# The way from a gated linear attention to the first cross-attention, taken in half batches

**Profiler page.** One profiled execution on the slowest core, in us unless ns is written; L12 is line 12 of the kernel. 1 busy time (PEld: TensorE's weight loads), 2 busy tenths in 40 slices (PEclk: granted clock), 3 DMA queues, 4 the chain that ended last, 5 costly groups with the idle time before them and its releaser, 6 DMA issues.

```text
span 303.6 us, 5387 instructions
## 1 busy us (share of the span) xinstructions
PE 274.1 (90%) x2068; PEld 211.5 (70%) x2068; DVE 180.6 (59%) x509; ACT 139.2 (46%) x259; POOL 59.1 (19%) x75
## 2 busy tenths in 40 slices
PE   7799996969998889999999999797989888999994
PEld 3489983546655577888878888465655655689994
DVE  3427768685667466376654548866756737934322
ACT  3653013348668445352463284356676824143410
POOL 4008983392000100100000000101100012092000
PEclk9999999989999999999999999997999979999999
DMA  7670006300000000000000002910000000000002
GB/s 244 217 342 0 1 2 174 107 0 0 2 0 3 2 0 0 2 0 3 0 0 2 0 0 72 416 69 2 0 2 2 0 2 1 0 2 0 3 0 69
DMA packets 4089, 13.23 MB, mean 44 GB/s; under 512 B 241, under 2 KB 2320, under 8 KB 3680
## 3 DMA queue, kind: packets, MB, share of 16 engines
q1 hardware_dynamic: 2832, 10.43, 9.0%
q0 software_dynamic: 1232, 2.47, 2.9%
HBM read 12.37 MB, written 0.52 MB: 42 GB/s over the span
## 4 chain that ended last, share of the span: by engine, by line
PE 66%; DVE 11%; ACT 11%; issue 4%; POOL 4%; DMA 2%; SPq 0%; DVEq 0%; ACTq 0%; POOLq 0%
PE banks L1055 57%; PE banks L1280 5%; POOL region_a L312 3%; DMA X<-in_x 2%; PE banks L1073 2%; DVE rowmax L919 2%; DVE stats L653 2%; DVE region_c L927 1%; PE banks L1496 1%; ACT region_a L469 1%; ACT nT L408 1%; ACT region_a L497 1%; ACT region_c L469 1%; ACT L578 1%; DVE X L986 1%
## 5 line engine op out<-in xcount | busy, mean ns | idle before, releaser
L1055 PE MATMUL banks<-region_a 128*128 128x128 f32 (+3 forms) x316 | 43.3, 288 | 2.3 <-ACT region_a L497 1.7
L1055 PEld LDWEIGHTS banks<-region_a 128*128 128x128 f32 x316 | 40.3, 198 | 5.1 <-ACT region_a L497 2.4
L578 ACT ACTIVATE region_a<-banks 128x512 f32<-128x512 f32 x32 | 19.0, 598 | 41.8 <-PE banks L1055 41.7
L971 DVE TENSOR_TENSOR region_a<-banks,region_a 128x512 f32<-128x512 f32 x32 | 21.8, 687 | 23.8 <-ACT region_a L578 23.6
L1280 PE MATMUL banks<-early_sb,region_c 128*103 128x128 f32 (+1 forms) x192 | 30.1, 293 | 6.0 <-ACT region_c L469 2.0
L1280 PEld LDWEIGHTS banks<-early_sb,region_c 128*103 128x103 f32 (+1 forms) x192 | 23.1, 162 | 14.1 <-issue 5.5
L1055 PEld LDWEIGHTS banks<-region_b,region_a 128*128 128x128 f32 x256 | 30.9, 192 | 1.9 <-issue 0.5
L1055 PE MATMUL banks<-region_b,region_a 128*128 128x128 f32 x256 | 31.3, 275 | 0.0
L919 DVE TENSOR_REDUCE rowmax<-banks 128x16 f32<-128x1232 f32 x16 | 23.0, 1439 | 10.3 <-PE banks L1055 10.2
L1055 PE MATMUL banks<-xhi,whi 128*128 128x512 f32 x64 | 27.4, 429 | 1.5 <-DVE region_a L971 1.3
L1055 PE MATMUL banks<-xlo,whi 128*128 128x512 f32 x64 | 25.3, 395 | 0.0
(11 more groups left out here) (167 smaller groups left out, 442.8 us busy)
## 6 DMA issues: line engine op xcount, KB each, us to landing
region_e<-in_ffn SPq DMA_DIRECT2D x1, 4096.0 KB, 12.7
region_b<-in_ffn SPq DMA_DIRECT2D x1, 3072.0 KB, 10.2
whi<-in_ffn POOLq DMA_DIRECT2D x1, 2048.0 KB, 8.9
work_sb<-in_work SPq DMA_DIRECT2D x1, 1257.0 KB, 9.7
X<-in_x SPq DMA_DIRECT2D x2, 256.0 KB, 4.9
out<-X SPq DMA_DIRECT2D x2, 256.0 KB, 2.4
early_sb<-in_early SPq DMA_DIRECT2D x1, 448.5 KB, 3.5
region_a<-in_glamask SPq DMA_DIRECT2D x1, 288.0 KB, 7.2
```

The costliest lines, as they stand in the source:

```text
L578: act.activation(gact[:, u % 2, :], bank[2 * (u % 2)][:, :], ACT.Silu).then_inc(s.act, 1)
L971: dve.tensor_tensor(hid[:, i % 2, c, :], bank[2 * (u % 2) + 1][:, :], gact[:, u % 2, :], ALU.mult).then_inc(s.hid, 1)
L1055: return pe.matmul(o, lhsT=l, rhs=r, start=start, stop=stop, **kw)
```

**Starting point.**

- median of 3 runs: 307.04 us (304.99 to 307.11)
- the profiled execution's own time: 305.79 us
- its span in the profile: 303.6 us
- busy TensorE, weight load: 274.1 us (90%), 211.5 us (70%)
- busy VectorE, ScalarE, GpSimd: 180.6 us (59%), 139.2 us (46%), 59.1 us (19%)
- mean granted TensorE clock: 0.983 of full

**Task.**

```
# _gla: gated linear attention (GLA)
o = gla_scan(q, k, v, g)               # one head of 128
o = o * sigmoid(x @ W_g1.T @ W_g2.T)
mu, var = mean(o, -1), var(o, -1)
o = (o - mu) * rsqrt(var + 1e-5) * ln_w
return o @ W_out.T
...
x = x + _gla(layernorm(x))
x = x + cross_attention(ctx, ctx, layernorm(x), mask)   # 16 heads of 8
x = x + ffn_of_8_experts(layernorm(x))
# second layer: attention, cross-attention, experts, each with its residual
```

**Modification.** Each batch of this stretch is cut in two units of two tiles, with banks and semaphores of their own. The norm behind the GLA is no longer applied to the rows: the gated rows are transposed as they are and multiplied by output weights that were scaled by ln_w and centred beforehand (one more matmul with a matrix of -1/128, one scaling on ScalarE, one addition on VectorE), and 1/sigma multiplies the product where it is added to X. Moments and 1/sigma of that norm go beside the transpose and the matmul. The query is made unit by unit too. Only units 0 and 1 (batch 0) are done ahead of the cross-attention, and its first tile's scores wait for unit 0 alone; the rest of units 1, 2 and 3 is put into the cross-attention's tiles 0 to 4. The masks for the second layer go into tile 3, and GpSimd's second set of value blocks behind them. The second tile's scores use the same four banks as the first's (before, the other four). The fillers fall from 24 to 11 matmuls.

```diff
-LN_X, LN_GLA, LN_X0, LN_F0, LN_ATT, LN_X1, LN_F1, LN_F1E = range(8)
+LN_X, LN_X0, LN_X0E, LN_F0, LN_ATT, LN_X1, LN_F1, LN_F1E = range(8)
 LN_AT = {kb: n for n, kb in enumerate([
-    (LN_X, 0), (LN_X, 1), (LN_GLA, 0), (LN_GLA, 1), (LN_X0, 0), (LN_X0, 1), (LN_F0, 0), (LN_F0, 1),
+    (LN_X, 0), (LN_X, 1), (LN_X0, 0), (LN_X0E, 0), (LN_X0, 1), (LN_X0E, 1), (LN_F0, 0), (LN_F0, 1),
...
+def x0_unit(u):
+    return LN_X0E if u % 2 else LN_X0, u // 2
...
+O_BANK = (1, 3, 5, 6)
+OUT_BANK = (0, 2, 5, 6)
...
-FILL_GLA = (10, 3, 4, 3, 4)
+FILL_GLA = (5, 2, 4)
...
-            for l in range(2):
-                for b in range(B):
-                    key_blocks(l, b)
-                if l:
-                    pool.wait_ge(s.rowm, 1 + B)
-                for b in range(B):
-                    values(l, b)
+            for b in range(B):
+                key_blocks(0, b)
+            for b in range(B):
+                values(0, b)
+            for b in range(B):
+                key_blocks(1, b)
...
+            pool.wait_ge(s.rowm, 1 + B)
+            for b in range(B):
+                values(1, b)
...
+            act.activation(wln[:, :], ea("wout"), ACT.Copy, scale=ea("lnw")).then_inc(s.w_ln, 1)
...
-            for b in range(B):
-                ln_rstd(LN_GLA, b)
-                ln_out(LN_GLA, b, scale=ea("lnw"))
+            def gla_rstd(u):
+                act.wait_ge(s.g_moments, u + 1)
+                act.activation(glogvar[:, 2 * u:2 * u + 2], gmoments[:, 2 * u:2 * u + 2, 1], ACT.Ln, bias=tiny[:, 0:1]).then_inc(s.g_logvar, 1)
+                act.wait_ge(s.g_logvar, u + 1)
+                act.activation(grstd[:, 2 * u:2 * u + 2], glogvar[:, 2 * u:2 * u + 2], ACT.Exp, scale=-0.5).then_inc(s.g_rstd, 1)
+            def gla_turned(u):
+                act.wait_ge(s.og_T, u + 1)
+                act.copy(pair(g1T, u), bank[4][:, 0:2 * P]).then_inc(s.ogT_ready, 1)
+            def query0(u):
+                act.wait_ge(s.q_mm, u + 1)
+                act.activation(qT[:, u // 2, (u % 2) * 2 * P:(u % 2 + 1) * 2 * P], bank[7 if u else 0][:, 0:2 * P], ACT.Identity,
+                               bias=wk("bq0")).then_inc(s.xq_ready, 1)
...
                     if l == 0:
                         if i == 0:
+                            gla_turned(2)
+                            ln_out(LN_X0E, 0)
+                            query0(1)
+                            gla_rstd(2)
+                            gla_turned(3)
+                        if i == 2:
                             ln_out(LN_X0, 1)
+                        if i in (3, 4):
+                            query0(i - 1)
...
+                        if i == 0:
+                            ln_rstd(LN_X0, 1)
+                            gla_rstd(3)
+                        if i == 1:
+                            ln_rstd(LN_X0E, 1)
...
+            for u in range(2):
+                gla_turned(u)
+                gla_rstd(u)
             ln_rstd(LN_X0, 0)
             ln_out(LN_X0, 0)
-            ln_rstd(LN_X0, 1)
-            query(0, 0)
+            ln_rstd(LN_X0E, 0)
+            query0(0)
...
+                    dve.tensor_tensor(woutc[:, :], wln[:, :], bank[2][:, 2 * D:3 * D], ALU.add).then_inc(s.w_c, 1)
...
-            gated(0)
-            dve.wait_ge(s.og_ready, 1)
-            ln_moments(LN_GLA, 0, ogv)
-            gated(1)
-            ln_norm(LN_GLA, 0, ogv)
-            dve.wait_ge(s.og_ready, B)
-            ln_moments(LN_GLA, 1, ogv)
-            ln_norm(LN_GLA, 1, ogv)
...
+            def gated(u):
+                dve.wait_ge(s.o_ready, u + 1)
+                dve.wait_ge(s.gate_ready, u // 2 + 1)
+                dve.tensor_tensor(pair(og, u), bank[O_BANK[u]][:, 0:2 * P], pair(gate, u), ALU.mult).then_inc(s.og_ready, 1)
+            def gla_moments(u):
+                dve.wait_ge(s.og_ready, u + 1)
+                for t in (2 * u, 2 * u + 1):
+                    last = dve.bn_stats(gstats[:, t, :], tile(og, t))
+                last.then_inc(s.g_stats, 1)
+                dve.wait_ge(s.g_stats, u + 1)
+                for t in (2 * u, 2 * u + 1):
+                    last = dve.bn_aggr(gmoments[:, t, :], gstats[:, t, :])
+                last.then_inc(s.g_moments, 1)
+            def add_gla(u):
+                dve.wait_ge(s.p_out, u + 1)
+                dve.wait_ge(s.g_rstd, u + 1)
+                for j in range(2):
+                    t = 2 * u + j
+                    last = dve.scalar_tensor_tensor(out=X[:, t, :], in0=bank[OUT_BANK[u]][:, j * P:(j + 1) * P],
+                                                    scalar=grstd[:, t:t + 1], in1=X[:, t, :], op0=ALU.mult, op1=ALU.add)
+                last.then_inc(s.x_gla, 1)
+            def x0_moments(u):
+                dve.wait_ge(s.x_gla, u + 1)
+                ln_moments(*x0_unit(u), X)
+            for u in range(2):
+                gated(u)
+                gla_moments(u)
             add_gla(0)
-            dve.wait_ge(s.x_gla, 1)
-            ln_moments(LN_X0, 0, X)
+            x0_moments(0)
+            add_gla(1)
             ln_norm(LN_X0, 0, X)
-            add_gla(1)
-            dve.wait_ge(s.x_gla, B)
-            ln_moments(LN_X0, 1, X)
-            ln_norm(LN_X0, 1, X)
+            x0_moments(1)
+            gated(2)
+            ln_norm(LN_X0E, 0, X)
+            gla_moments(2)
+            gated(3)
...
                     if l == 0:
+                        if i == 0:
+                            add_gla(2)
+                            x0_moments(2)
+                            gla_moments(3)
+                        if i == 1:
+                            ln_norm(LN_X0, 1, X)
+                            add_gla(3)
+                            x0_moments(3)
+                        if i == 2:
+                            ln_norm(LN_X0E, 1, X)
+                        if i == 3:
+                            key_masks()
...
+                    last = mm(bank[2][:, 2 * D:3 * D], minus[:, :], wln[:, :])
...
+            def gla_turn(u):
+                pe.wait_ge(s.level_kept, B * LEVELS)
+                pe.wait_ge(s.og_ready, u + 1)
+                if u:
+                    pe.wait_ge(s.ogT_ready, u)
+                for j in range(2):
+                    last = pe.transpose(bank[4][:, j * P:(j + 1) * P], tile(og, 2 * u + j), ident)
+                last.then_inc(s.og_T, 1)
+            def gla_out(u):
+                pe.wait_ge(s.ogT_ready, u + 1)
+                pe.wait_ge(s.state_ready, 3 * B)
+                pe.wait_ge(s.w_c, 1)
+                for j in range(2):
+                    last = mm(bank[OUT_BANK[u]][:, j * P:(j + 1) * P], tile(g1T, 2 * u + j), woutc[:, :])
                 last.then_inc(s.p_out, 1)
+            def query0(u):
+                turned(*x0_unit(u))
+                mm(bank[7 if u else 0][:, 0:2 * P], wk("wq0"), pair(nT, u)).then_inc(s.q_mm, 1)
...
-                if g == 1:
-                    pe.wait_ge(s.nT, LN_AT[LN_X0, 1] + 1)
-                elif g:
-                    pe.wait_ge(s.probs_ready, 1 if g == 2 else g)
-                t, at = i % TPB, score_bank(g)
+                if l == 0 and i % 2 == 0:
...
+                    if l == 0:
                         if i == 0:
+                            ln(LN_X0E, 0)
+                            gla_out(2)
+                            query0(1)
+                            gla_turn(3)
+                            gla_out(3)
+                            warm(FILL_GLA[2], bank[4])
+                        if i == 2:
+                            pe.wait_ge(s.xq_ready, 2)
                             ln(LN_X0, 1)
-                            scores(l, 1)
-                    elif i < NT and (l, i) != (1, 1):
-                        scores(l, i)
...
-            pe.wait_ge(s.x_gla, 1)
-            warm(FILL_GLA[2], bank[4])
+            for u in range(2):
+                gla_rows(u)
+            gla_turn(0)
+            gla_rows(2)
+            gla_out(0)
+            gla_turn(1)
+            gla_rows(3)
+            gla_out(1)
+            pe.wait_ge(s.half_in, 16)
+            warm(FILL_GLA[0], bank[7])
             ln(LN_X0, 0)
-            warm(FILL_GLA[3], bank[4])
-            query(0, 0)
-            pe.wait_ge(s.x_gla, B)
+            warm(FILL_GLA[1], bank[0])
+            query0(0)
+            gla_turn(2)
             pe.wait_ge(s.maskT, 1)
-            warm(FILL_GLA[4], bank[4])
-            pe.wait_ge(s.vb_ready, 2 * B)
+            pe.wait_ge(s.vb_ready, B)
```

More of the change, by code:

```diff
@@ L47, with queries @@
 ASCALE = float(D) ** -0.5
-LN_X, LN_GLA, LN_X0, LN_F0, LN_ATT, LN_X1, LN_F1, LN_F1E = range(8)
+LN_X, LN_X0, LN_X0E, LN_F0, LN_ATT, LN_X1, LN_F1, LN_F1E = range(8)
 LN_AT = {kb: n for n, kb in enumerate([
-    (LN_X, 0), (LN_X, 1), (LN_GLA, 0), (LN_GLA, 1), (LN_X0, 0), (LN_X0, 1), (LN_F0, 0), (LN_F0, 1),
+    (LN_X, 0), (LN_X, 1), (LN_X0, 0), (LN_X0E, 0), (LN_X0, 1), (LN_X0E, 1), (LN_F0, 0), (LN_F0, 1),
```

(138 more changed lines are left out.)

8 lines of the change are left out of this document (2 added, 6 removed).

**Estimate beforehand.** No engine was taken as full: a chain hopping between VectorE, ScalarE and TensorE bounds this stretch. An entrance gain of 7 us, partly lost in tiles 0 to 3, leaves 4 us net: 302.6 us, between 299.8 and 305.2.

**Outcome.** Change in run time: -1.1%.

The kernel with the change took 302.25 us in the median of 4 runs (301.69 to 303.56), the kernel before, beside it, 307.08 us (304.99 to 307.63): a ratio of 0.9887, with a 95% interval of 0.9843 to 0.9931. The profiled execution took 302.23 us, its span is 300.3 us.

The account below looks back on a forecast made before the run.

Parts of the forecast that it names:

- three ways of shortening the entrance: From first gating multiplication to first row maximum, 14.9 us before: three cuts, together an estimated gain of 7 us.
- half batches: At the entrance: units of two tiles halve every link; four tiles took 0.87 us for statistics, 1.12 us for normalization.
- the norm off the path: At the entrance: the first norm's normalization (1.12 us for four tiles) and its wait for 1/sigma leave the path.
- batch 1 out of the way: At the entrance: most of batch 1's work no longer stands ahead of tile 0; no size of its own.
- tile 1's scores lose their own banks: In tiles 0 to 3: tile 1's scores start only behind tile 0's subtraction, filler matmuls ahead; no size of its own.
- about 5 us a tile: Tiles 0 to 3: expected pace with 4.5 us of VectorE work, 1 us of masks and tile 1's banks lost.
- net gain of 4 us: Whole kernel: what stays of the 7 us entrance gain; nothing later should take it back.
- the query in tile 4: Tile 4: TensorE sets the pace as before, with one short query more; no cost given.
- scores of tile 4: Cross-attention's tile 4: its scores, at 75.58 us before, were to come near 71.5 us.
- The feared opposite: Cross-attention: TensorE's low clock could last through four tiles, costing some 2 us each, for a time of 310 us.
- halved durations: New VectorE queue at the entrance: walked with each operation at half its time, gating near 44.8 us, first row maximum near 53.

**Why the prediction was right, and where its reasons were not.**

The forecast was 302.6 us, between 299.8 and 305.2; the kernel took 302.25 us. Below, the entrance is the way from the first gating multiplication behind the GLA to the row maximum of the cross-attention's first tile (tile 0), "from the input" means counted from the first use of the second half of x in the same trace, and tile 5's row maximum is the point behind which the traces run nearly alike.

- **The main cause of the shorter time is the algebra; on top of it the halves add little.** With the centred weights and 1/sigma at the sum alone, in whole batches, tile 5's row maximum came 2.16 us earlier than in the kernel before (from the input), and 2.34 with the second layer's masks moved into tile 3 as well; the whole change reaches 2.56. To the end of the span the three gain 2.10, 2.30 and 2.28 us. In the same rounds the kernel with weights and late masks took 302.93 us and the whole change 301.75, against 306.24 before. Weights alone, timed in other rounds, took 303.82 us against 305.32; the interval of that ratio (0.9902 to 0.9997) leaves their share of the time open between almost nothing and most of it, and it is the traces, one execution each, that put it at 2.16 of 2.56. The normalization of 1.12 us for a batch, and the wait for 1/sigma ahead of it, no longer stand between gating and matmul. No run has the halves without the algebra, so what they would be worth by themselves is not shown.
- **The forecast named three ways of shortening the entrance and added them up: half batches, the norm off the path, batch 1 out of the way.** The sum was good: it put the entrance at 8.2 us (44.8 to 53) and it took 8.56, against 14.90 before. But halves and batch 1 behind the first tile win 4.71 us there (the first row maximum at 51.90 against 56.61 with weights and late masks only) and, with the banks that they give up, lose all but 0.24 by tile 5; with more filler matmuls in TensorE's waits one execution kept 1.27 us more. The forecast priced what is given back as one sum and did not ask which of the three parts it takes away.
- **It said that part of the gain goes because tile 1's scores lose their own banks and wait for tile 0's subtraction.** That happens: the kernel before with only that order of tiles needed 19.70 us from the first row maximum to tile 4's, instead of 16.85, and took 309.24 us. The change needs 21.13. But that run also stood longer at half of TensorE's clock, and of its 2.85 us some 1.1 are slower scores and masks of tile 1. So the lost banks account for about 1.7 to 2.85 of the 4.28 us, by estimate; what is left falls to batch 1's work inside the tiles, behind part of which tile 1's scores start 1.2 us late, and which no run takes out at the full clock.
- **The step that was mis-sized is "about 5 us a tile" and so the net gain of 4 us.** From the input, 7.28 us were won up to the first row maximum where the forecast had 7.2. Of these 4.28 went again by tile 4 where the forecast let 3.1 go, and 0.44 more with the query in tile 4, which it named and put at nothing: 2.56 are left instead of 4. That scores of tile 4 came at 71.56 us, as forecast (71.5), is luck: the input was 1.02 us early. The stretch from the first row maximum to tile 4's took 21.13 us where the estimate makes 20, and the fall of TensorE's clock is about as large as the difference; the sum had no term for it, the forecast had it only as a risk. After a wait of 2.0 us 12 transposes ran at half clock and took 2.72 us; with filler matmuls in the waits the clock stayed full, the stretch took 19.87 us and tile 4 came 1.27 us earlier. The kernel before had a stretch at half clock of about the same length, so the clock explains the tiles' length and not the difference between the two kernels. A section of the Trainium skill, "TensorE: Matmul & The Clock Gate", Part 1, says that the throttled state is the default and that activity releases it; these two traces agree, with 0.50 granted behind the empty wait and 1.00 behind the filled one.
- **The forecast of about 4 us less came true as a time partly by the input.** The timed difference is 4.8 us between the medians and 3.5 by the ratio 0.9887 (0.0113 of 307.08). The traces show 3.58 by tile 5, of which 2.56 are the change's and 1.02 the arrival of x in these two executions. How much of the timed difference is arrival stays open, since the timed runs leave no such row.
- **The feared opposite, the low clock lasting through four tiles for 310 us, did not come,** but it is close by: with batch 1's halves ahead of the tiles, where nothing covers their hops, the clock stood at half from 58 to 71 us and the kernel took 312.80 us. Bare hops and clock aren't parted in that run; together they cost these half batches more than they won.
- **Half the elements are not half the time.** The forecast walked the new queue with halved durations. Gating 256 columns took 0.41 us where 512 took 0.68, so two halves cost VectorE 0.14 us more. The Trainium skill's "VectorE: DVE Perf Modes" states in the heading of its section "The TRN2 errata — SBUF-src ops pay a fixed extra latency per instruction" that operations with a source in SBUF pay a fixed extra latency per instruction; these two rows agree in kind (this operation also reads PSUM), and the case has no row that sizes that cost alone.

**What to carry to other kernels.**

Count a shortened entrance only from the point where the old pace is reached again: here the first result came 8.3 us earlier, and 4.7 of them were gone five tiles later. Ask of each part of a bundled change which resource it takes away downstream, such as the banks that let the second tile overlap the first, and try the part that removes work by itself, since it may hold nearly all of the gain. No run here keeps the halves and tile 1's own banks together, which would be the next thing to try. And look at the granted clock of both traces in the same stage before charging a longer stage to one cause: the variant with the old work and the new tile order was longer partly by its clock.

**What was not expected of the hardware.**

- The second half of x was first used at 8.75 us in the trace before and between 7.10 and 8.62 us in the others, and up to the gating everything moves with it (36.55 us from that row to the gating before, 35.61 after). A third of the difference between two spans can come from there, so traces are better compared from such a row than from zero.
- Waits of one length did not always end in a low clock. In the change half the clock followed a wait of TensorE of 2.0 us; in the kernel before with the new tile order a wait of 2.13 us ahead of tile 3's scores was followed by the full clock (the scores took 0.80 us).
- Executions of one kernel differ along with TensorE's clock, and by as much as these kernels differ: among thirteen of the kernel before, those with a mean granted clock of 0.989 have spans of 301.6 and 301.8 us, those with 0.972 have 305.3 and 305.7.
- Beside the centred weights in whole batches, late masks brought the gating forward by 1.09 us (35.58 against 36.67 from the input), and by tile 5 only 0.18 of that was left: the first addition to X waited 1.60 us for TensorE instead of 0.69, as the transposes stand behind the GLA's last matmuls and three fillers there.
